# A graph network of two layers on one core: where the last stage's weights are split, and which buffers share a home

### Which function is being tuned?

```python
h = relu(layernorm(x))
x = x + L0(h)                       # relational convolution, 8 bases of 512x512
h = relu(layernorm(x))              # x is "x1", h is "h1" in the kernel
# second layer
m   = mish(mish(cat(h[src], h[dst], edge_attr) @ W1 + b1) @ W2 + b2)
agg = segment_sum(m, dst)
u   = mish(cat(h, agg) @ W3 + b3)
y   = h + u @ W4 + b4
x   = x + layernorm(y) * gamma + beta
```

### What does the change do?

The weights of the last stage (w3's second half, w4) are loaded and split by POOL inside the edge stage, in the places of X, U1 and of the attribute buffers, as those come free; the last stage no longer loads or splits them. `w3a` moves to the place of x1 (its first 8 tiles) and `ht_late` to the place of h1 (its first 6 tiles), so that 8 tiles of x1 and 6 of h1 are stored and read back rather than 10 and 10. The stores of x1 are issued behind the weight loads. The third products of tile 8 come before the last sums, their rows before the last messages. The rows b4, gamma and beta are loaded by SP's queue instead of ScalarE's, and POOL adds b4 to h1 ahead of the product, where VectorE had added it behind.

```diff
-            ht_late = sbuf(kept, "ht_late", [P, NT, D], F32R)
+            w3a_hi = sbuf(kept, "w3a_hi", [P, KC, D], F32R)
+            w3a_lo = sbuf(kept, "w3a_lo", [P, KC, D], F32R)
         x1 = sbuf(whole, "x1", [NP, NT, D])
...
-                w3a_hi = sbuf(kept, "w3a_hi", [P, KC, D], F32R)
-                w3a_lo = sbuf(kept, "w3a_lo", [P, KC, D], F32R)
+                ht_late = sbuf(kept, "ht_late", [P, NT, D], F32R)
             h1 = sbuf(st, "h1", [NP, NT, D])
...
 # node_products, SP: stores of x1 (8 tiles, not 10) now behind the loads of w3 and w2;
 # stores of h1 only for t < H1_AWAY (6)
-            for t in range(0, NT, 2):
-                for own in NP_CUTS:
-                    eng.dma_start(x1_v[own, t:t + 2, :], x1[own, t:t + 2, :]).then_inc(x1_out, 16)
...
+            for t in range(0, X1_AWAY, 2):
+                for own in NP_CUTS:
+                    eng.dma_start(x1_v[own, t:t + 2, :], x1[own, t:t + 2, :]).then_inc(x1_out, 16)
...
 # node_products, ScalarE
-                if t == NT - 1:
+                if t == NT - 2:
                     eng.wait_ge(w3a_in, 48)
-                    eng.wait_ge(h1_out, 16 * NT)
+                    eng.wait_ge(x1_out, 16 * X1_AWAY)
+                    eng.wait_ge(h_at, NT)
                     eng.activation(w3a_hi[:, :, :], w1ab[:, 0:KC, :], ACT.Copy).then_inc(w3a_hi_at, 1)
...
 # edge_mlp, TensorE
             if j == GROUPS:
-                third_products(Z3_LATE, Z3_LATE + 1)
+                third_products(Z3_LATE, NT - 1)
...
 # edge_mlp, POOL
+        def split(raw, hi, lo, done):
+            for c in range(KC):
+                eng.tensor_copy(hi[:, c, :], raw[:, c, :]).then_inc(w34_at, 1)
+                eng.wait_ge(w34_at, done + 2 * c + 1)
+                eng.tensor_tensor(lo[:, c, :], raw[:, c, :], hi[:, c, :].bitcast(F32), ALU.subtract)\
+                    .then_inc(w34_at, 1)
+
+        last = T if general else REAL
+        eng.wait_ge(z1_mm, last)
+        eng.sem_inc(raw_free, 1)
+        eng.wait_ge(raw_in, 32)
+        eng.wait_ge(hid, GROUPS)
+        split(raw3, w3_hi, w3_lo, 0)
+        eng.wait_ge(t_mm, last)
+        split(raw4, w4_hi, w4_lo, 2 * KC)
...
 # node_mlp, ScalarE
-            for n, v in enumerate((b4, gamma, beta)):
-                for own in NP_CUTS:
-                    eng.dma_start(rows[own, n, :], v.partition_broadcast(own.stop - own.start))\
-                        .then_inc(rows_in, 16)
...
-            for c in range(KC):
-                eng.wait_ge(w3_in[c], 16)
-                eng.activation(w3_hi[:, c, :], raw[:, c, :], ACT.Identity)\
-                    .then_inc(w_hi_at, 1)
...
 # node_mlp, POOL
+            for t in turns[0] + turns[1]:
+                input_low(t)
             eng.wait_ge(rows_in, 96)
-            eng.wait_ge(x1_back, 16 * NT)
+            eng.wait_ge(h1_back, 16 * H1_AWAY)
+            for g, tiles in enumerate(turns):
+                for t in tiles:
+                    eng.tensor_tensor(h1[:, t, :], h1[:, t, :], rows[:, 0, :], ALU.add).then_inc(y_at, 1)
+                if g + 2 < len(turns):
+                    for t in turns[g + 2]:
+                        input_low(t)
+            eng.wait_ge(x1_back, 16 * X1_AWAY)
...
 # node_mlp, VectorE
                     eng.wait_ge(mm4, t + 1)
+                    eng.wait_ge(y_at, t + 1)
                     eng.tensor_tensor(h1[:, t, :], h1[:, t, :], p4[0:NP, t % 2, :], ALU.add)\
                         .then_inc(y_a, 1)
                     eng.wait_ge(y_a, t + 1)
-                    eng.tensor_tensor(h1[:, t, :], h1[:, t, :], rows[:, 0, :], ALU.add)\
-                        .then_inc(y_at, 1)
-                    eng.wait_ge(y_at, t + 1)
                     eng.bn_stats(stats[:, t, :], h1[:, t, :]).then_inc(stat, 1)
...
-            for c in range(KC):
-                eng.wait_ge(w_hi_at, c + 1)
-                eng.tensor_tensor(w3_lo[:, c, :], raw[:, c, :], w3_hi[:, c, :].bitcast(F32),
-                                  ALU.subtract)\
-                    .then_inc(w_lo_at, 1)
-            eng.wait_ge(w_hi_at, KC + 1)
-            eng.tensor_tensor(w4_lo[:, :, :], raw[:, KC:2 * KC, :], w4_hi[:, :, :].bitcast(F32),
-                              ALU.subtract).then_inc(w_lo_at, 1)
```

More of the change, by code:

```diff
@@ L56 @@
 REAL = -(-E // P)
+X1_AWAY = 8
+H1_AWAY = 2 * (NT - Z3_LATE)
 HALF_PI = 1.5707963267948966
@@ L194, in gnn_kernel @@
                 with ExitStack() as st2:
-                    edge_mlp(nc, st2, sbuf, psum, sem, aggt, edge_weights, first_half, xa_rows,
+                    late_weights = edge_mlp(nc, st2, sbuf, psum, sem, aggt, edge_weights, first_half, xa_rows,
                              xb_parts, edge_attr, src_idx, dst_idx, dst_e, dst_row, dst_rel,
-                             win_node, iota, ident, wide)
+                             win_node, iota, ident, wide, w3, w4)
             with ExitStack() as st2:
-                node_mlp(nc, st2, sbuf, psum, sem, x1, x1_v, h1, h1_v, z3a, aggt, ident, w3, w4, b4, gamma, beta,
-                         out_v)
+                node_mlp(nc, st2, sbuf, psum, sem, x1, x1_v, h1, h1_v, z3a, aggt, ident, late_weights,
+                         b4, gamma, beta, out_v)
 def layer0_stages(nc, st, sbuf, psum, sem, G, first_parts, x1, src_idx, dst_idx, dst_row, dst_rel,
@@ L800, in _ @@
             for t in range(NT):
-                if t % 2 == 0:
+                if t % 2 == 0 and t < H1_AWAY:
                     eng.wait_ge(h_at, t + 2)
@@ L915, in _ @@
                 if t == Z3_LATE:
-                    eng.wait_ge(x1_out, 16 * NT)
+                    eng.wait_ge(h1_out, 16 * H1_AWAY)
                 eng.activation(ht(t, 0), view,
@@ L963, in edge_mlp @@
 def edge_mlp(nc, st, sbuf, psum, sem, aggt, edge_weights, first_half, xa_rows, xb_parts, edge_attr,
-             src_idx, dst_idx, dst_e, dst_row, dst_rel, win_node, iota, ident, wide):
+             src_idx, dst_idx, dst_e, dst_row, dst_rel, win_node, iota, ident, wide, w3, w4):
     w2_hi, w2_lo, wc_hi, wx, b2b = edge_weights
@@ L982, in edge_mlp @@
     XB = sbuf(st, "XB", [P, 2, D])
+    with ExitStack() as late:
+        w3_hi = sbuf(late, "w3_hi", [P, KC, D], F32R)
+        w3_lo = sbuf(late, "w3_lo", [P, KC, D], F32R)
+        w4_hi = sbuf(late, "w4_hi", [P, KC, D], F32R)
+        w4_lo = sbuf(late, "w4_lo", [P, KC, D], F32R)
     X = sbuf(st, "X", [P, 2, GF])
@@ L986, in edge_mlp @@
     h_lo = sbuf(st, "h_lo", [P, 2, D], F32R)
+    with ExitStack() as late:
+        raw3 = sbuf(late, "raw3", [P, KC, D])
+        raw4 = sbuf(late, "raw4", [P, KC, D])
     ea = sbuf(st, "ea", [P, 2, TG * P])
@@ L1030, in edge_mlp @@
     agg_zero = sem(st, "agg_zero")
+    raw_free = sem(st, "raw_free")
+    raw_in = sem(st, "raw_in")
+    w34_at = sem(st, "w34_at")
     pe_turns = sem(st, "l1_pe_turns")
@@ L1193, in step @@
             if j == GROUPS:
-                third_products(Z3_LATE + 1, NT)
+                third_products(NT - 1, NT)
         third_products(Z3_EARLY, 5)
@@ L1443, in step @@
                 times(U2, X2, i, d - 2, sin2, msg)
+            if j == GROUPS:
+                third_rows(Z3_LATE, NT - 1)
             if there(j, 2):
@@ L1485, in dve_program @@
             steps(eng, step, 1, GROUPS)
-            third_rows(Z3_LATE, NT - 1)
             step(0, GROUPS + 1, GROUPS + 1)
@@ L1591, in _ @@
                     windows(i, d)
+            eng.wait_ge(raw_free, 1)
+            eng.dma_start(raw3[:, :, :], w3[D:2 * D, :].rearrange("(c p) n -> p c n", p=P))\
+                .then_inc(raw_in, 16)
+            eng.dma_start(raw4[:, :, :], w4.rearrange("(c p) n -> p c n", p=P)).then_inc(raw_in, 16)
         @block.gpsimd
@@ L1607, in _, with node_mlp @@
             branch(eng, dve_program)
-def node_mlp(nc, st, sbuf, psum, sem, x1, x1_v, h1, h1_v, z3a, aggt, ident, w3, w4, b4, gamma, beta, out_v):
+    return w3_hi, w3_lo, w4_hi, w4_lo
+def node_mlp(nc, st, sbuf, psum, sem, x1, x1_v, h1, h1_v, z3a, aggt, ident, late_weights,
+             b4, gamma, beta, out_v):
     turns = [(t, t + 1) for t in range(0, NT - 2, 2)] + [(NT - 2,), (NT - 1,)]
     NORM_A = 6
[L1618 to L1622, removed]
+    w3_hi, w3_lo, w4_hi, w4_lo = late_weights
     in_hi = sbuf(st, "in_hi", [P, 2, KC, NP], F32R)
@@ L1637, in node_mlp @@
     p4 = psum(st, "p4", [P, 2, D])
[L1638 to L1641, removed]
     x1_back = sem(st, "x1_back")
@@ L1683, in _ @@
         def _(eng):
-            w3_v = w3.rearrange("(c p) n -> p c n", p=P)
-            for c in range(KC):
[L1686 to L1689, removed]
+            for n, v in enumerate((b4, gamma, beta)):
+                for own in NP_CUTS:
+                    eng.dma_start(rows[own, n, :], v.partition_broadcast(own.stop - own.start))\
+                        .then_inc(rows_in, 16)
+            for t in range(0, H1_AWAY, 2):
                 for own in NP_CUTS:
                     eng.dma_start(h1[own, t:t + 2, :], h1_v[own, t:t + 2, :]).then_inc(h1_back, 16)
```

(30 more changed lines are left out.)

### What did one profiled run look like?

The page is one execution under the profiler, slowest core; times in us unless marked ns, Lnnn a source line. Parts: engine busy times, 40 slices in busy tenths (PEclk is TensorE's granted clock), DMA queues, the critical chain, the costliest instruction groups (busy, mean ns, idle before and its releaser), DMA issues. The chain is left out here.

```text
span 1507.9 us, 23444 instructions
## 1 busy us (share of the span) xinstructions
PE 1367.4 (91%) x7382; PEld 1143.9 (76%) x7382; DVE 1016.6 (67%) x1857; ACT 867.1 (58%) x763; POOL 489.5 (32%) x510
## 2 busy tenths in 40 slices
PE   3888887999999698799999999999999999998784
PEld 2777776777777576578888888888888888887562
DVE  7777776454434763677777777777777777764356
ACT  8200000333333211598888888888888888885561
POOL 1677776130000004533333333333333333300240
PEclk9999999999999799899999999999999999998797
DMA  5577776222222754333333333333333333200802
GB/s 145 169 206 205 207 220 181 73 78 71 77 78 63 263 170 136 100 94 94 87 87 88 88 93 95 94 94 87 87 87 88 89 90 93 79 23 6 209 0 68
DMA packets 71130, 164.41 MB, mean 109 GB/s; under 512 B 13454, under 2 KB 14006, under 8 KB 71078
## 3 DMA queue, kind: packets, MB, share of 16 engines
q0 software_dynamic: 26800, 87.84, 20.5%
q1 hardware_dynamic: 43336, 75.00, 17.4%
q10 hardware_dynamic: 942, 0.94, 0.3%
HBM read 145.75 MB, written 17.99 MB: 109 GB/s over the span
## 5 line engine op out<-in xcount | busy, mean ns | idle before, releaser
L1499 POOL DMA_INDIRECT X<-xa_rows,src_idx x167 | 160.8, 963 | 473.0 <-DVE U L1341 410.8
L1111 PE MATMUL pz<-w_hi,h_hi 128*128 128x512 f32 x668 | 270.9, 405 | 0.0
L1111 PE MATMUL pz<-w_hi,h_lo 128*128 128x512 f32 x668 | 261.9, 392 | 0.0
L1111 PE MATMUL pz<-w_lo,h_hi 128*128 128x512 f32 x668 | 261.1, 391 | 0.0
L453 ACT ACTIVATE wb_hi<-coef 128x512 fp32r<-128x512 f32 x64 | 40.5, 632 | 355.5 <-PEq L510 210.7
L334 PE MATMUL l_ps<-S,rows 128*128 128x128 f32 x1344 | 185.2, 286 | 32.6 <-DMA rows<-h_rows,src_idx 13.7
L334 PEld LDWEIGHTS l_ps<-S,rows 128*128 128x128 f32 x1344 | 163.9, 194 | 54.0 <-issue 41.1
L1341 DVE TENSOR_TENSOR U<-U,X 128x2048 f32<-128x2048 f32 (+1 forms) x83 | 189.1, 2278 | 5.2 <-ACT U L1241 5.0
L328 POOL DMA_INDIRECT rows<-h_rows,src_idx x168 | 163.1, 971 | 61.2 <-PE l_ps L334 30.7
L1118 PEld LDWEIGHTS pg<-one,U 128*128 128x128 f32 x1336 | 166.4, 191 | 11.0 <-issue 0.9
L1348 DVE TENSOR_TENSOR h_lo<-pt,h_hi 128x512 fp32r<-128x512 f32 x167 | 115.2, 690 | 78.6 <-ACT h_hi L1250 58.7
(11 more groups left out here) (193 smaller groups left out, 2342.1 us busy)
## 6 DMA issues: line engine op xcount, KB each, us to landing
coef<-in_bases SPq DMA_DIRECT2D x64, 256.0 KB, 2.7
ea<-in_edge_attr SPq DMA_DIRECT2D x84, 128.0 KB, 2.7
wx<-xb_parts SPq DMA_DIRECT2D x168, 64.0 KB, 1.8
h_rows<-h SPq DMA_DIRECT2D x10, 448.0 KB
xb_parts<-parts_b SPq DMA_DIRECT2D x10, 448.0 KB
w1ab<-in_w SPq DMA_DIRECT2D x4, 1024.0 KB, 8.1
rows<-h_rows,src_idx POOLq DMA_INDIRECT x168, 3.7
dst_b<-in_dst_e SPq DMA_DIRECT2D x42, 64.0 KB, 2.4
```

The costliest lines, as they stand in the source:

```text
L1111: mm = eng.matmul(pz2[:, k % 2, :], part[:, k % 2, c * P:(c + 1) * P], w[:, c, :], start=(n == 0), stop=(n == 3 * KC - 1))
L1499: eng.indirect_dma_start(X[:, s, k * D:(k + 1) * D], None, xa_rows, bass.IndirectOffsetOnAxis(ap=src_idx[:, t:t + 1], axis=0))\
```

### What were the times without the change?

| what | value |
|---|---|
| time, median of 3 | 1504.99 us |
| the profiled execution's own time | 1509.67 us |
| its span | 1507.9 us |
| busy: TensorE (PE) / VectorE (DVE) / ScalarE (ACT) / GpSimd (POOL) | 91 / 67 / 58 / 32 % |
| granted TensorE clock, 1362 to 1380 us | 1.00 |
| granted TensorE clock, 1380 to 1393 us | 0.76 |
| granted TensorE clock, 1393 to 1400 us | 0.50 |
| granted TensorE clock, 1400 to 1411 us | 0.82 |
| DMA rate, 1400 to 1411 us | 278 GB/s |

### What was predicted before the run?

Waits rather than throughput were taken to set the time where the change acts. Gains of 6.5, 8.5, 0.5 and 5 us sum to 20.5 us, less 0.5 us for costs: 1485 us forecast, range 1479 to 1493.

### Did it help?

The kernel now needs 1.2% less time.

| kernel | median us | ratio to the kernel before, 95% interval | node products us | edge stage us | last stage us |
|---|---|---|---|---|---|
| before | 1505.66 | 1 | 88.20 | 808.08 | 114.97 |
| changed | 1488.69 | 0.9883 [0.9855, 0.9911] | 81.08 | 807.90 | 105.13 |

The change makes the kernel faster: 17.6 us by the ratio (0.0117 x 1505.66). The stage columns are read from the one profiled execution of each kernel: a stage runs from the issue of its first load to that of the next stage, the last one to the end of the span. Starts are 496.65, 584.85 and 1392.93 us in the kernel before, 494.59, 575.67 and 1383.57 us in the changed one. The two spans differ by 19.2 us; 2.06 us of that lie ahead of the node products, in code that the change does not touch. Across all profiles of this study that point lies between 490.3 and 496.7 us.

A forecast was written before the change was run, and what follows sets the result against it.

The forecast's parts named there:

- End of the node products: Node products' end: with w3a in x1's place, the split ends before TensorE asks; two tiles follow gapless at full clock; 6.5 us.
- Start of the last stage: Last stage's start: first product waits only for in_hi and in_lo; first Z pair ends near 1402.7, not 1411.45; 8.5 us.
- The edge stage's end: Edge stage's end: messages first and tile 8 earlier fill a gap of TensorE; 0.5 us.
- The tail: Last stage's tail: adding b4, about 6 us on the chain, is done earlier by POOL; 5 us taken as gain.
- The way to slower that the prediction named: POOL's queue of splits, b4 and in_lo stretches VectorE at edge stage's end, delays in_lo or y: 1513 us; slower 0.02.
- the costs: POOL's sixteen split operations in the edge stage, some 20 us, may slow VectorE; x1 stores, some 4 us, have slack; 0.5 us.

### Why was the prediction right in its main, and where it was not?

The kernel went from 1505.66 to 1488.69 us. The main cause is two waits that were taken away, each of them a wait of TensorE and of the first rows behind its products for a weight to be split: w3a at the end of the node products, w3 and w4 at the start of the last stage. With both put back, and b4 given back to VectorE, the kernel took 1504.15 us, where the changed one beside it took 1490.19 us.

**End of the node products (6.5 us forecast).** The waits and the size were right. The stage went from 88.20 to 81.08 us, 7.1 us. Moving only the copy of w3a_hi back behind the last tile made it 86.22 us, so 5.1 us are the earlier split's, and TensorE stood 3.33 us for w3a_lo again. The forecast that the products would then run at the full clock held too: TensorE's granted clock was 0.50 in the 4 us behind the pause before, and 1.00 throughout the two tiles now. One detail was wrong: not the last store of xb ends the stage, but the second row z3a. It ends at 575.39 us, 0.28 us ahead of the next stage's first load, and the distance is 0.28 to 0.29 us in all eight profiles, wherever the store lies.

**Start of the last stage (8.5 us forecast).** The mechanism was right, the size a little too large. The first product came 1.93 us behind the stage's start instead of 6.32, as forecast; the first Z pair (VectorE's sums Z of the w3 products for the first two tiles) ended 11.17 us behind it instead of 18.52, 7.3 us. The forecast had the first two tiles take about 7 us from their first product; they took 8.52 us, because TensorE, which had paused ahead of the stage, ran at a granted clock of 0.50 (1.2 GHz) for 5.6 us, with products 0.43 us apart, and only then with products 0.23 us apart. With the weights loaded and split in the last stage again, the pair ended 16.52 us behind the start: 5.3 us are the split's, and about 2 us came with the loads of rows that moved and the tiles that needn't be read back; w4's load, on the chain that ended last, took 9.02 us there and 10.99 us in the kernel before.

**The edge stage's end (0.5 us forecast).** It gained 0.18 us. The gap of 0.46 us ahead of the window sums closed, but the granted clock fell there as before (0.84 from 1370 to 1381 us, 0.76 in the stretch of before), and the last tile's products ran at half pace for most of their time. POOL's sixteen operations took 17.2 us (copies of 0.62 us but for one of 2.63, subtractions of 1.29 us), not 20, and did not lengthen the stage: it took 807.90 us against 808.08 before, and on one chip 805.68 us with these operations and 805.80 us without them.

**The tail (5 us forecast).** This is the step that failed: the six additions of b4 on VectorE's chain, 5.7 us on the chain of before, were taken to be gained nearly in full. From the first Z pair to the end the changed kernel, of which two profiles were taken, gained 2.5 us in the first and lost 0.4 us in the second; over all profiles with b4 on POOL the mean is 2.8 us shorter than over those with b4 on VectorE. With b4 given back to VectorE the time did not change measurably (ratios to the kernel before 0.9884 against 0.9883 and 0.9876). The chain of before already held the reason: its additions of b4 took 0.95, 1.55 and 1.07 us where POOL worked and 0.69 us where it did not; POOL's additions of beta ran from 1457.97 to 1472.16 us. From the timeline of the kernel before:

```profile
1457.61 0.95 DVE L1828 TENSOR_TENSOR h<-h,rows 125x512 f32<-125x512 f32 x1
...
1457.97 14.19 POOL L1815 TENSOR_TENSOR x<-x,rows 125x512 f32<-125x512 f32 x10
...
1459.90 1.55 DVE L1828 TENSOR_TENSOR h<-h,rows 125x512 f32<-125x512 f32 x1
...
1469.93 1.07 DVE L1828 TENSOR_TENSOR h<-h,rows 125x512 f32<-125x512 f32 x1
...
1472.35 0.69 DVE L1828 TENSOR_TENSOR h<-h,rows 125x512 f32<-125x512 f32 x1
```

Taking the additions away did not take the collision away. It moved to the normalisations, which became 6.90 us for three tiles instead of 4.36. With POOL's additions of beta left out they took 4.36 us, and the kernel 1483.04 us, 0.58% less than the changed one by the ratios. Part of the expected gain also stayed hidden: without the additions, VectorE's sum of h and the w4 product (y) for tile 8 has to wait 0.85 us for TensorE, which it had not before.

The way to slower that the prediction named, POOL as the engine that gives back more than the waits bring, was right in its place and far too large in its size: the collision at the tail cost 3.3 us in one profile and 6.9 us in the other, and of POOL's other work only the first in_lo (1.16 us, at the stage's start) lay on the chain that ended last.

The forecast was 1485 us and the kernel took 1488.69: by the profiles the four parts brought 7.1, 7.3, 0.2 and 2.5 us rather than 6.5, 8.5, 0.5 and 5, less 0.5 for the costs. Of these costs POOL's operations in the edge stage came to nothing that shows; what the later stores of x1 cost, no run singles out.

### What carries over to other kernels?

As this kernel shows, a weight that is loaded and split where a stage begins can cost its arrival, the split and the slow start of a TensorE that had to pause; where a buffer of the stage before comes free early, an engine with time to spare can do both there. When an operation is to be taken from VectorE, compare the lengths of equal operations on the chain: where they differ, look at what the other engines do at that moment. Here POOL's additions were in the way, and the cost stayed when the operation went; it went when those additions were left out. Whether moving them in time does as much was not tried.

### What did the runs show of the hardware?

In these kernels POOL and VectorE got in each other's way when both read two operands from SBUF, the on-chip memory. In the changed kernel VectorE's normalisations took 1.4 to 1.74 instead of 0.75 us while POOL added, but the additions that read one operand from PSUM, the memory of TensorE's sums, took 0.68 us in the same stretch (1450.75 and 1452.07). The Trainium skill, in SBUF — State Buffer, section Who interferes with whom, says that a VectorE instruction with two SBUF inputs contends with a GpSimd instruction that reads SBUF; the trace agrees.

It was not expected that one operation could be held for many of the other engine's. In the second profile of the changed kernel a VectorE multiplication of 0.69 us took 7.60 us and ended only when POOL's row of ten additions was over. The section SBUF: two separate sides of the same page of the Trainium skill says that, of two such instructions, the one that starts first gets the shared pair of ports for the whole instruction and the other is blocked. If VectorE's came next, that would be a wait of at most one addition, an estimate of 1.25 us from POOL's 12.45 us for ten; the measured 7.60 us decide. The phase does not explain it: the multiplication began 5.39 us behind the start of POOL's row here, and 5.40 us behind it in the first profile, where it took 1.42 us. What decides between the two stays open.

TensorE's granted clock was not the same in two profiles of the same code. In the changed kernel and in the one with w3a_hi copied later, whose last stages have the same code, the first products with w4 took 7.62 and 5.86 us for 24. The windows behind the first products show the clock (from:to and length in us; busy us and instructions of PE, PEld, DVE, ACT and POOL; PEclk, the granted clock; DMA share; GB/s):

```profile
1395.00:1404.00 9.00, 6.54 (x28) 4.87 (x26) 1.43 (x2) 7.27 (x8) 6.14 (x5) 0.87 0.98 228
1404.00:1432.00 28.00, 26.37 (x112) 20.85 (x112) 12.40 (x18) 15.54 (x17) 10.33 (x10) 0.92 0.00 1
```

```profile
1401.00:1410.00 9.00, 5.75 (x29) 4.21 (x27) 1.81 (x2) 7.94 (x10) 6.15 (x5) 1.00 0.95 227
1410.00:1438.00 28.00, 25.83 (x117) 20.56 (x118) 13.87 (x22) 16.75 (x18) 11.17 (x10) 1.00 0.00 1
```

The first fence is of the changed kernel, the second of the other. TensorE was granted 0.87 and 0.92 in the one, 1.00 (2.4 GHz) in the other, after the same idle time of 2.43 us ahead of its transposes. These products (1.76 us) and what lies between VectorE's multiplication and them (0.45 us) make 2.2 us, nearly all of the 2.3 us by which these last stages differ; so one profile cannot fix the length of such a stage more closely than this. What decided the clock is not shown.
